# One float32 matmul in two column blocks in place of two fp32r matmuls with split operands, for the expert bias

## The chip, the cores and the metric

The kernel runs on one core of a Trainium2 chip. The metric is the device time of one execution in microseconds. Three runs of the kernel before gave 600.34, 600.61 and 601.12 us.

## What is computed

For a tensor x of 128 batches, 64 channels and 1024 positions, a state-space convolution is followed by a router that mixes expert biases, with a residual:

```python
y = irfft(rfft(u, 2 * L) * rfft(K, 2 * L))[..., :L] + u * D[:, None]     # u is x, K from the modes
y = y * (arange(L) < length[:, None, None])
logits = y.reshape(T, 1024) @ router_weight.T + router_bias              # T tokens, 64 experts
w, idx = top_k(softmax(logits), 8)
w_dense = zeros((T, 64)).at[arange(T)[:, None], idx].add(w)
out = x + y * w.sum(-1, keepdims=True) + w_dense @ expert_bias
```

A token is one batch and one channel; its 1024 positions are the router's features. The change touches the last line: the sum of the weights and the product with the expert bias.

## The kernel before, in words

The 64 channels are done in 32 groups (G) of two. In a group each engine runs a list that is written out by hand; four groups are unrolled (UNROLL), and hardware loops run over the middle ones. The stages of one group are spread over three: while group g is convolved, the router works on g - 1, and weight sum, bias and output are done for g - 2. Semaphores alone order the engines.

TensorE in group g (`group` of the tensor block) does: the first half of the convolution of the first channel (`convolve`, L1166); the logits of g - 1 (`logits`, L1219: eight float32 matmuls with weights of 64 columns, for even and odd chunks of positions in the two halves of the array's columns); the weight sum of g - 2 (`weight_sums`, L1249) and the first half of its bias (`bias`, L1262 and L1264); the transposes of the logits to tokens (`tokens`, L1228); `middle` (L1177) for the second channel; the second half of the first channel's convolution (L1166); the second half of the bias; the odd tiles of the second channel (`odds`); a filter (L1119); the transposes of the weights (`weights`, L1238); the even tiles (`evens`).

The eight router weights of a token come from VectorE and are written twice side by side (`weight2`), so their transpose (`weight_p`, in PSUM) has the 64 experts twice along the partitions. ScalarE copies it into `weight_t`, rounded to fp32r (L620). VectorE then replaces the lower 64 partitions by what the rounding lost (`low_weights`, L917). So one matmul over 128 rows adds high and low parts of the weights. The expert table stands twice along the partitions, too, and is split at the start into `ebt_hi` (ScalarE, L580) and `ebt_lo` (VectorE, L1021). For each 128 positions and 256 tokens (two channels) the bias is one matmul with `ebt_hi` and one with `ebt_lo` into `bias_p`; the weight sum is one matmul with a matrix of ones into `wsum_p`. VectorE multiplies the masked convolution by the weight sum (`scale`, L924) and adds the bias (`mix`, L933), each in two halves of four chunks, and GpSimd adds x (L401).

`bias` waits on the semaphore `mixed` before its first matmul, since both halves write the same PSUM region `bias_p`: the second half must wait until VectorE has added the first one. In one of four groups VectorE also builds the tables for the next eight filters (`make_tables`, L701 and after) ahead of that `mix`, and in another it reduces phases (`reduce_phases`, L685 and L687) ahead of the mask of the even tiles (`masked_evens`, L869).

The last group isn't paired with a next one: its two channels go through router, sum and bias one after the other (`last_logits` L1327, `last_weight_sum` L1350, `last_bias` L1369 and L1371, `last_low_weights` L976), the bias into the convolution's own PSUM region. For the second channel, x is placed there first by a matmul with the identity (`place_x`, L1359), and VectorE adds each half to the output (`last_mix`, L991).

Of the kernel before, what the change touches and what calls it, by code (L numbers as in the profile page):

```python
# [33 lines left out]
P = 128  # L34
# [33 lines left out]
def build(nc, x, x_rev, lens, modes, d_skip, router, router_bias, expert_bias, steps, offsets, l_index,  # L68
          identity, out):
    ctx = ExitStack()  # L70
    with ctx:
# [6 lines left out]
        def sem(name):  # L78
            return ctx.enter_context(nc.semaphore(name))
# [27 lines left out]
        rwt = sb("rwt", [P, NC, E])  # L107
        rbias = sb("rbias", [P, 1])
        ebt = sb("ebt", [P, L])
        ebt_hi = sb("ebt_hi", [P, L], F32R)  # L110
        ebt_lo = sb("ebt_lo", [P, L], F32R)
        ident = sb("ident", [P, P])
        ones = sb("ones", [P, P], F32R)
        logit_t = sb("logit_t", [P, 2 * B])
        token = sb("token", [P, 2, E])
# [7 lines left out]
        weight2 = sb("weight2", [P, 2, 2, E])  # L123
        weight_t = sb("weight_t", [P, 2 * B], F32R)
        weight_last = sb("weight_last", [P, 2 * B], F32R)

# [98 lines left out]
        weight_mm = sem("weight_mm")  # L225
        weight_hi_ready = sem("weight_hi_ready")
        weight_t_ready = sem("weight_t_ready")
        expert_hi_ready = sem("expert_hi_ready")
        expert_lo_ready = sem("expert_lo_ready")
        wsum_mm = sem("wsum_mm")  # L230
# [136 lines left out]
        def _(pool):  # L367
            nc.gpsimd.memset(zeros[:, :], 0.0).then_inc(zeros_made, 1)
            nc.gpsimd.memset(ones[:, :].bitcast(F32), 1.0).then_inc(zeros_made, 1)
            nc.gpsimd.memset(dsk[:, :], 0.0).then_inc(zeros_made, 1)  # L370
            nc.gpsimd.memset(tab_w[:, :, :], 0.0).then_inc(zeros_made, 1)
# [119 lines left out]
        def _(act):  # L491
# [87 lines left out]
            act.wait_ge(consts_loaded, 112)  # L579
            nc.scalar.activation(ebt_hi[:, :], ebt[:, :], ACT.Copy).then_inc(expert_hi_ready, 1)  # L580
            round_filter(1)
            sines(0, 4)

            def group(g, it, k):
# [30 lines left out]
                if there(g - 1) and there(g + 1):  # L615

                    act.wait_ge(weight_mm, g)
                    if not (isinstance(g, int) and g == 1):
                        act.wait_ge(bias_mm, 2 * (g - 1))
                    nc.scalar.activation(weight_t[:, :], weight_p, ACT.Copy).then_inc(weight_hi_ready, 1)  # L620

# [14 lines left out]
            def last_weights(j):  # L636

                act.wait_ge(weight_mm, G + j)
                nc.scalar.activation(weight_last[:, j * B:(j + 1) * B], last_weight_p[j], ACT.Copy)\
                  .then_inc(weight_hi_ready, 1)  # L640

            act.wait_ge(weight_mm, G - 1)
            act.wait_ge(bias_mm, 2 * (G - 2))
            nc.scalar.activation(weight_t[:, :], weight_p, ACT.Copy).then_inc(weight_hi_ready, 1)
            last_logits(0)
# [8 lines left out]
        def _(dve):  # L654
# [258 lines left out]

            def low_weights(g):

                dve.wait_ge(weight_hi_ready, g + 1)
                nc.vector.tensor_tensor(weight_t[E:P, :], weight_p[E:P, :], weight_t[E:P, :].bitcast(F32),  # L917
                                        ALU.subtract).then_inc(weight_t_ready, 1)

            def scale(g, k, half):  # L920
# [50 lines left out]

            def last_low_weights(j):

                cols = slice(j * B, (j + 1) * B)
                dve.wait_ge(weight_hi_ready, G + j)
                nc.vector.tensor_tensor(weight_last[E:P, cols], last_weight_p[j][E:P, :],  # L976
                                        weight_last[E:P, cols].bitcast(F32), ALU.subtract).then_inc(weight_t_ready, 1)

            def last_scale(j, c0, c1):
# [31 lines left out]
            def group(g, it, k):  # L1011
# [5 lines left out]
                if there(g + 1):  # L1017
                    split(g + 1, k + 1)
                if isinstance(g, int) and g == 0:
                    dve.wait_ge(expert_hi_ready, 1)  # L1020
                    nc.vector.tensor_tensor(ebt_lo[:, :], ebt[:, :], ebt_hi[:, :].bitcast(F32), ALU.subtract)\  # L1021
                      .then_inc(expert_lo_ready, 1)
                if there(g - 1):
# [30 lines left out]
                if tables_next and k == 0:  # L1054
                    reduce_phases(it + 1, 0, HB, *steady, steps=(0, 1))
                if there(g - 1):
                    low_weights(g - 1)
                if there(g + 2):
# [16 lines left out]
            weigh(G - 2)  # L1075
            low_weights(G - 2)
            masked(*last, 0, 1)
# [8 lines left out]
            masked(*last, 1, 1)  # L1086
            last_low_weights(0)

            last_scale(0, HALF, NC)
# [4 lines left out]
            last_mix(0, HALF, NC, 1, 1)  # L1094
            last_low_weights(1)
            last_mix(0, 0, HALF, 2, 1)
            last_scale(1, HALF, NC)
            last_mix(1, HALF, NC, 3, 2)
            last_scale(1, 0, HALF)
            last_mix(1, 0, HALF, 4, 3)  # L1100


        @block.tensor
        def _(pe):
# [127 lines left out]
            def weights(g):  # L1232
# [19 lines left out]
            def bias(g, half):  # L1252
                if isinstance(g, int) and g == 0 and half == 0:

                    pe.wait_ge(expert_lo_ready, 1)
                if not (isinstance(g, int) and g == 0 and half == 0):

                    pe.wait_ge(mixed, 2 * g + half)
# [19 lines left out]
            def group(g, it, k):  # L1278
# [66 lines left out]
            def last_weight_sum(j):  # L1345

                if j == 0:
                    pe.wait_ge(scaled, 2 * (G - 1))
                pe.wait_ge(weight_t_ready, G + j)
                nc.tensor.matmul(last_wsum_p[j], ones[:, :], weight_last[:, j * B:(j + 1) * B], start=True, stop=True)\  # L1350
                  .then_inc(wsum_mm, 1)

            def place_x():

                pe.wait_ge(x_loaded[(G - 1) % 2], 16 * (G // 2))
                pe.wait_ge(z_half, 4 * G)
                for half in range(2):
                    cs = slice(half * HALF, (half + 1) * HALF)
                    ins = nc.tensor.matmul(y[1][:, cs, :], ident[:, :], xs[(G - 1) % 2][:, cs, 1, :], start=True,  # L1359
                                           stop=False)  # L1360
                ins.then_inc(x_placed, 1)

            def last_bias(j, half):
# [15 lines left out]
            bias(G - 3, 0)  # L1379
            convolve(*last, 0, 0, begin=6)  # L1380
            logits(G - 2, UNROLL - 2)
            bias(G - 3, 1)
# [7 lines left out]
            last_logits(0)  # L1390
            convolve(*last, 1, 1, end=3)
            last_tokens(0)
            bias(G - 2, 1)
# [4 lines left out]
            last_tokens(1)  # L1398
            last_bias(0, 0)
            last_bias(0, 1)  # L1400
            place_x()
            last_weights(1)
            last_weight_sum(1)
            last_bias(1, 1)
            last_bias(1, 0)

# [48 lines left out]
```

## Time and profile before

| What | Time or share |
|---|---|
| median of three runs | 600.61 us |
| the profiled execution, its own time | 600.7 us |
| its span, first to last instruction | 598.6 us |
| TensorE matmuls | 566.4 us busy, 95% |
| VectorE | 474.9 us busy, 79% |
| ScalarE | 256.2 us busy, 43% |
| GpSimd | 211.6 us busy, 35% |
| bias, both matmuls (L1262, L1264) | 61.3 and 61.1 us busy |
| logits (L1219) | 60.4 us busy |
| weight sums (L1249) | 11.8 us busy |
| low parts of the weights on VectorE (L917) | 13.3 us busy |

Shares are of the span. Busy times of lines on TensorE may overlap, because a matmul's record begins before the one ahead of it has ended; the distance between starts says more than a duration. L1219 is line 1219 of the kernel before.

### The profile page before, as it was taken

To read this page: it belongs to the slowest core of one execution; us is meant where nothing else is said; L and a number is where in the kernel's file an instruction comes from. 1 tells how busy PE (TensorE), PEld (TensorE's weight loads), DVE (VectorE), ACT (ScalarE), POOL (GpSimd) and SP (SyncE) were. 2 spreads that over 40 slices of the span, in tenths; PEclk is the share of its full clock that TensorE was granted. 3 is DMA by queue.
4 is the path that set the end of the run, shared out by engine and by line. 5 is a ranking of instruction groups with operands and counts; after the bars stand their busy time and mean duration, and the time that the engine had idled before them with its cause. 6 is when DMAs were issued, how large, how long until landed. Compare 5 with 4: busy or idle time off the path is not lost.

```text
span 598.6 us, 11239 instructions
## 1 busy us (share of the span) xinstructions
PE 566.4 (95%) x3675; PEld 485.7 (81%) x3675; DVE 474.9 (79%) x942; ACT 256.2 (43%) x601; POOL 211.6 (35%) x127
## 2 busy tenths in 40 slices
PE   0688999999999999999999999999999999999995
PEld 0567888889888888888888888888888988888884
DVE  7867877888779887798778887798868987776775
ACT  4157433664265623654345632655226533332110
POOL 3300234443342445333343443413453332323424
PEclk9999999999999999999999999999999999999998
DMA  6268899999998999999989999989999999999743
GB/s 225 70 209 287 274 350 359 342 360 342 326 327 304 331 358 359 316 338 325 342 308 342 363 358 330 322 306 336 333 358 317 326 329 353 347 342 345 260 180 141
DMA packets 69784, 186.14 MB, mean 311 GB/s; under 512 B 8708, under 2 KB 40708, under 8 KB 57604
## 3 DMA queue, kind: packets, MB, share of 16 engines
q1 hardware_dynamic: 69764, 185.89, 89.4%
q8 instruction: 11, 0.18, 0.1%
q14 instruction: 9, 0.07, 0.0%
HBM read 151.14 MB, written 34.73 MB: 311 GB/s over the span
## 4 chain that ended last, share of the span: by engine, by line
PE 86%; DVE 7%; DMA 4%; issue 2%; ACT 1%; SPq 0%; DVEq 0%
PE y L1166 33%; PE y L1177 26%; PE bank_t L1219 9%; PE bias_p L1262 5%; PE bias_p L1264 5%; PE bank_s L1119 2%; DVE ph_int L685 2%; DMA us<-in_x_rev 2%; PE bank_s L1249 2%; PE bank_t L1238 2%; DMA toe<-filters 1%; PE bank_t L1228 1%; DVE zs L670 1%; DMA filters<-k_parts 1%; DVE zs L869 1%
## 5 line engine op out<-in xcount | busy, mean ns | idle before, releaser
L401 POOL TENSOR_TENSOR zs<-zs,xs 128x1024 f32<-128x1024 f32 x62 | 148.3, 2392 | 269.0 <-DVE zs L933 205.6
L1166 PE MATMUL y<-u_hi,toe 128*128 128x512 f32 x744 | 200.4, 345 | 0.0
L1166 PEld LDWEIGHTS y<-u_hi,toe 128*128 128x128 f32 x744 | 130.9, 189 | 10.0
L1166 PE MATMUL y<-u_lo,toe 128*128 128x384 f32 (+1 forms) x372 | 128.2, 353 | 0.0
L1177 PE MATMUL y<-u_hi,toe_g 128*128 128x512 f32 x480 | 119.0, 321 | 0.0
L1177 PEld LDWEIGHTS y<-u_hi,toe_g 128*128 128x128 f32 x480 | 85.6, 189 | 4.9
L878 DVE TENSOR_TENSOR zs<-y,mask 128x512 f32<-128x512 f32 x68 | 46.7, 687 | 41.7 <-PE y L1166 41.7
L933 DVE TENSOR_TENSOR zs<-zs,bias_p 128x1024 f32<-128x1024 f32 x62 | 75.3, 1214 | 5.1 <-PE bias_p L1264 5.1
L848 DVE TENSOR_TENSOR u_lo<-us,u_hi 128x2048 fp32r<-128x2048 f32 x32 | 77.3, 2416 | 0.9 <-ACT u_hi L497 0.9
L1177 PE MATMUL y<-u_lo,toe_g 128*128 128x512 f32 x240 | 77.1, 321 | 0.0
L497 ACT ACTIVATE u_hi<-us 128x2048 fp32r<-128x2048 f32 x32 | 61.4, 1917 | 34.9 <-PE y L1177 32.5
L1166 PEld LDWEIGHTS y<-u_lo,toe 128*128 128x128 f32 x372 | 70.1, 188 | 7.5
L924 DVE TENSOR_TENSOR zs<-zs,bank_s 128x1024 f32<-128x1024 f32 x62 | 75.1, 1212 | 0.5 <-PE bank_s L1249 0.5
L411 POOL TENSOR_TENSOR pairs<-us 128x512 f32<-128x512 f32 x30 | 38.4, 1280 | 90.2 <-DVE s_lo L855 90.2
L1219 PE MATMUL bank_t<-zs,rwt 128*64 128x256 f32 x496 | 60.4, 385 | 2.5 <-DVE zs L869 1.3
L560 ACT ACTIVATE k_parts<-bank_s 34x128 fp32r<-34x128 f32 x32 | 8.7, 271 | 124.5 <-DVE bank_s L837 113.4
L1262 PE MATMUL bias_p<-weight_t,ebt_hi 128*128 128x256 f32 x248 | 61.3, 281 | 0.1
L1264 PE MATMUL bias_p<-weight_t,ebt_lo 128*128 128x256 f32 x248 | 61.1, 280 | 0.0
L1177 PE MATMUL y<-s_hi,toe_f 128*128 128x512 f32 (+1 forms) x240 | 60.9, 326 | 0.0
L1219 PEld LDWEIGHTS bank_t<-zs,rwt 128*64 128x64 f32 x496 | 32.9, 136 | 27.7 <-issue 8.8
L1262 PEld LDWEIGHTS bias_p<-weight_t,ebt_hi 128*128 128x128 f32 x248 | 46.7, 188 | 2.0 <-DVE zs L933 0.4
L1264 PEld LDWEIGHTS bias_p<-weight_t,ebt_lo 128*128 128x128 f32 x248 | 46.6, 188 | 1.2
(159 smaller groups left out, 785.2 us busy)
## 6 DMA issues: line engine op xcount, KB each, us to landing
us<-in_x_rev SPq DMA_DIRECT2D x32, 1024.0 KB, 9.1
toe_g<-filters SPq DMA_DIRECT2D x32, 1024.0 KB, 11.4
xs<-in_x SPq DMA_DIRECT2D x32, 1024.0 KB, 11.1
toe<-filters SPq DMA_DIRECT2D x31, 1024.0 KB, 7.1
out_dram<-zs SPq DMA_DIRECT2D x31, 1024.0 KB, 5.8
toe_f<-filters SPq DMA_DIRECT2D x60, 256.0 KB, 9.1
filters<-k_parts SPq DMA_DIRECT2D x32, 34.0 KB
out_dram<-zs SPq DMA_DIRECT2D x2, 512.0 KB, 2.7
```

The lines of the kernel that those rows point to most:

```text
L401: nc.gpsimd.tensor_tensor(zs[k % 4][:, cs, :, :], zs[k % 4][:, cs, :, :], xs[k % 2][:, cs, :, :], ALU.add).then_inc(final, 1)
L411: nc.gpsimd.tensor_tensor(pairs[j][:, :, :], us[k % 2][:, 0::2, j, :], us[k % 2][:, 1::2, j, :], ALU.add).then_inc(s_ready[j], 1)
L497: nc.scalar.activation(u_hi[k % 2][:, :, :, :], us[k % 2][:, :, :, :], ACT.Copy)\
L848: nc.vector.tensor_tensor(u_lo[k % 2][:, :, :, :], us[k % 2][:, :, :, :], u_hi[k % 2][:, :, :, :].bitcast(F32), ALU.subtract)\
L878: nc.vector.tensor_tensor(zs[k][:, cs, j, :], y[j][:, cs, :], mask[:, cs, :], ALU.mult)\
L924: nc.vector.tensor_tensor(zv, zv, wsum_p.unsqueeze(1).broadcast_to([P, HALF, 2 * B]), ALU.mult)\
L933: nc.vector.tensor_tensor(zv, zv, bias_p[:, :, :, :].rearrange("p t q n -> p q t n"), ALU.add)\
L1166: ins = nc.tensor.matmul(y[j][:, lo:hi, :], tiles[k % 2][:, part, d * P:(d + 1) * P], u[:, lo - d:hi - d, j, :], start=(n == 0), stop=(n = ...
L1177: ins = nc.tensor.matmul(into[:, d:HALF, :], tile(part, d), moving[:, 0:HALF - d, :], start=first and n == 0, stop=n == len(work) - 1, ski ...
L1219: ins = nc.tensor.matmul(logit_p[odd * E:(odd + 1) * E, :], rwt[:, 2 * q + odd, :], zs[k % 4][:, 2 * q + odd, :, :], start=(q == 0), stop= ...
L1262: nc.tensor.matmul(bias_p[:, odd, q, :], ebt_hi[:, cols], weight_t[:, :], start=True, stop=False)
L1264: ins = nc.tensor.matmul(bias_p[:, odd, q, :], ebt_lo[:, cols], weight_t[:, :], start=False, stop=True)
```

## The change

The weights are no longer rounded and split: `weight_t` and `weight_last` are float32 and hold ScalarE's copy, and VectorE's subtraction goes. The expert table is no longer split, either: its float32 form is used, and its lower 64 rows, which meet the second copy of the weights, are zeros. A matmul with 128 output rows becomes two, one for each 64 columns of the array. The matrix of ones for the weight sum becomes one of 0.5 in float32, as the weights stand there twice. The wait on `mixed` is taken out of `bias` and put earlier: before the weight sum for the first half, and before the last two matmuls of the convolution for the second half. In the last group `last_bias` takes all eight chunks in one go with one signal at the end.

```diff
+        halves = sb("halves", [P, E])
...
-        weight_t = sb("weight_t", [P, 2 * B], F32R)
-        weight_last = sb("weight_last", [P, 2 * B], F32R)
+        weight_t = sb("weight_t", [P, 2 * B])
+        weight_last = sb("weight_last", [P, 2 * B])
...
+            nc.gpsimd.memset(halves[:, :], 0.5)
...
-            nc.scalar.activation(ebt_hi[:, :], ebt[:, :], ACT.Copy).then_inc(expert_hi_ready, 1)
...
-                    nc.scalar.activation(weight_t[:, :], weight_p, ACT.Copy).then_inc(weight_hi_ready, 1)
+                    nc.scalar.activation(weight_t[:, :], weight_p, ACT.Copy).then_inc(weight_t_ready, 1)
...
-                    nc.vector.tensor_tensor(ebt_lo[:, :], ebt[:, :], ebt_hi[:, :].bitcast(F32), ALU.subtract)\
-                      .then_inc(expert_lo_ready, 1)
...
-                if there(g - 1):
-                    low_weights(g - 1)
...
-            last_low_weights(0)
...
-            last_low_weights(1)
...
-            last_mix(1, 0, HALF, 4, 3)
+            last_mix(1, 0, HALF, 4, 2)
...
+            def bias_free(g, half):
+
+                if not (isinstance(g, int) and g == 0 and half == 0):
+                    pe.wait_ge(mixed, 2 * g + half)
+
             def weight_sums(g):
 
+                bias_free(g, 0)
...
-                nc.tensor.matmul(wsum_p, ones[:, :], weight_t[:, :], start=True, stop=True)\
-                  .then_inc(wsum_mm, 1)
+
+                for side in range(2):
+                    ins = nc.tensor.matmul(wsum_p[side * E:(side + 1) * E, :], halves[:, 0:E], weight_t[:, :],
+                                           start=True, stop=True)
+                ins.then_inc(wsum_mm, 1)
 
             def bias(g, half):
...
                 for q in range(2):
                     for odd in range(2):
-                        cols = bass.ts(4 * half + 2 * q + odd, P)
-                        nc.tensor.matmul(bias_p[:, odd, q, :], ebt_hi[:, cols], weight_t[:, :],
-                                         start=True, stop=False)
-                        ins = nc.tensor.matmul(bias_p[:, odd, q, :], ebt_lo[:, cols], weight_t[:, :],
-                                               start=False, stop=True)
+                        for side in range(2):
+                            at = (4 * half + 2 * q + odd) * P + side * E
+                            ins = nc.tensor.matmul(bias_p[side * E:(side + 1) * E, odd, q, :], ebt[:, at:at + E],
+                                                   weight_t[:, :], start=True, stop=True)
                 ins.then_inc(bias_mm, 1)
...
                 elif not (isinstance(g, int) and g == 0):
-                    convolve(g, it, k, 0, 1)
+                    if there(g - 2):
+                        convolve(g, it, k, 0, 1, end=22)
+                        bias_free(g - 2, 1)
+                        convolve(g, it, k, 0, 1, begin=22)
+                    else:
+                        convolve(g, it, k, 0, 1)
...
-                chunks = range(half * HALF, (half + 1) * HALF)
-                for n, c in enumerate(chunks):
-                    nc.tensor.matmul(y[j][:, c, :], ebt_hi[:, bass.ts(c, P)], weight_last[:, cols],
-                                     start=(j == 0 and n == 0), stop=False)
-                    ins = nc.tensor.matmul(y[j][:, c, :], ebt_lo[:, bass.ts(c, P)], weight_last[:, cols],
-                                           start=False, stop=(n == HALF - 1))
-                if j or half:
-                    ins.then_inc(bias_mm, 1)
+                for n in range(HALF):
+                    for bank in range(2):
+                        for side in range(2):
+                            at = (HALF * bank + n) * P + side * E
+                            ins = nc.tensor.matmul(y[j][side * E:(side + 1) * E, HALF * bank + n, :],
+                                                   ebt[:, at:at + E], weight_last[:, cols], start=(j == 0),
+                                                   stop=True, skip_group_check=(j == 1))
+                ins.then_inc(bias_mm, 1)
...
-        "expert_bias": np.concatenate([eb, eb], axis=0),
+        "expert_bias": np.concatenate([eb, np.zeros_like(eb)], axis=0),
```

## Rows read from the trace of the kernel before

**Rows 1.** The page: engines' busy time, and the shares of the last chain.
```profile
PE 566.4 (95%) x3675; PEld 485.7 (81%) x3675; DVE 474.9 (79%) x942; ACT 256.2 (43%) x601; POOL 211.6 (35%) x127
...
PE 86%; DVE 7%; DMA 4%; issue 2%; ACT 1%; SPq 0%; DVEq 0%
```

**Rows 2.** Stretches: length, busy of five engines, granted clock, DMA share, GB/s.
```profile
48.00:202.00 154.00, 152.97 (x998) 131.67 (x994) 124.21 (x229) 77.24 (x178) 54.80 (x28) 1.00 0.95 330
...
271.00:566.00 295.00, 294.33 (x1927) 254.15 (x1927) 235.53 (x429) 124.25 (x290) 108.57 (x53) 1.00 0.95 332
```

**Rows 3.** Waits of TensorE: us in total, times, longest.
```profile
PE bank_s L1119 <- DVE tab_w L713: 19.7, 1, 19.7
...
PE bank_t L1219 <- DVE zs L869: 1.3, 6, 0.2
...
PE bank_t L1350 <- DVE weight_last L976: 0.7, 1, 0.7
```

**Rows 4.** Timeline of TensorE, logits to tokens: start, us, line, operands, count.
```profile
305.61 0.40 PE L1166 MATMUL y<-u_hi,toe 128*128 128x512 f32 x1
305.93 1.95 PE L1219 MATMUL bank_t<-zs,rwt 128*64 128x256 f32 x16
307.81 0.39 PE L1249 MATMUL bank_s<-weight_t,ones 128*128 128x256 f32 x1
308.04 0.28 PE L1262 MATMUL bias_p<-weight_t,ebt_hi 128*128 128x256 f32 x1
...
308.98 0.38 PE L1228 MATMUL bank_t<-ident,logit_t 128*128 128x128 f32 x2
```

**Rows 5.** Groups by form: count, busy us, mean ns of one, idle before.
```profile
L1262 PE MATMUL bias_p<-weight_t,ebt_hi 128*128 128x256 f32 x248 | 61.3, 281 | 0.1
L1219 PE MATMUL bank_t<-zs,rwt 128*64 128x256 f32 x496 | 60.4, 385 | 2.5 <-DVE zs L869 1.3 <-DVE zs L878 1.2
...
L1238 PE MATMUL bank_t<-ident,weight 128*128 128x128 f32 x62 | 13.6, 301 | 0.0
...
L917 DVE TENSOR_TENSOR weight_t<-bank_t,weight_t 64x256 fp32r<-64x256 f32 x31 | 13.3, 428 | 17.3 <-ACT weight_t L620 15.4 <-ACT weight_t L644 1.7
...
L701 DVE TENSOR_TENSOR tab_v<-sn,ex 128x512 f32<-128x512 f32 x7 | 4.8, 686 | 0.0
```

**Rows 6.** Timeline of TensorE in three narrow windows inside those logits.
```profile
306.20 0.39 PE L1219 MATMUL bank_t<-zs,rwt 128*64 128x256 f32 x2
...
306.42 0.39 PE L1219 MATMUL bank_t<-zs,rwt 128*64 128x256 f32 x2
...
307.50 0.39 PE L1219 MATMUL bank_t<-zs,rwt 128*64 128x256 f32 x2
```

**Rows 7.** Timeline of TensorE, second half of a bias, first and next.
```profile
315.76 0.28 PE L1262 MATMUL bias_p<-weight_t,ebt_hi 128*128 128x256 f32 x1
...
316.70 0.39 PE L1177 MATMUL y<-u_hi,toe_g 128*128 128x512 f32 x1
316.93 0.39 PE L1177 MATMUL y<-u_lo,toe_g 128*128 128x512 f32 x1
```

**Rows 8.** Timeline: mixes of VectorE in two groups, a late convolution record of one.
```profile
210.26 1.22 DVE L933 TENSOR_TENSOR zs<-zs,bias_p 128x1024 f32<-128x1024 f32 x1
...
211.37 0.44 PE L1166 MATMUL y<-u_lo,toe 128*128 128x512 f32 x1
...
312.26 1.22 DVE L933 TENSOR_TENSOR zs<-zs,bias_p 128x1024 f32<-128x1024 f32 x1
```

**Rows 9.** Timeline around logits that wait for the mask of the even tiles.
```profile
322.76 0.67 DVE L869 SCALAR_TENSOR_TENSOR zs<-y,mask 128x512 f32<-128x512 f32 x1
...
322.87 0.40 PE L1166 MATMUL y<-u_hi,toe 128*128 128x512 f32 x1
323.49 0.87 PE L1219 MATMUL bank_t<-zs,rwt 128*64 128x256 f32 x6 [0.22 <-DVE zs L869]
```

**Rows 10.** Timeline of the tail: second weight sum, and an add of the bias.
```profile
592.03 0.33 PE L1350 MATMUL bank_t<-weight_last,ones 128*128 128x128 f32 x1 [0.70 <-DVE weight_last L976]
...
593.35 0.69 DVE L991 TENSOR_TENSOR zs<-zs,y 128x512 f32<-128x512 f32 x1
```

More of the change, by code:

```diff
@@ L109, in build @@
         ebt = sb("ebt", [P, L])
-        ebt_hi = sb("ebt_hi", [P, L], F32R)
-        ebt_lo = sb("ebt_lo", [P, L], F32R)
         ident = sb("ident", [P, P])
         ones = sb("ones", [P, P], F32R)
+        halves = sb("halves", [P, E])
         logit_t = sb("logit_t", [P, 2 * B])
@@ L225, in build @@
         weight_mm = sem("weight_mm")
-        weight_hi_ready = sem("weight_hi_ready")
         weight_t_ready = sem("weight_t_ready")
-        expert_hi_ready = sem("expert_hi_ready")
-        expert_lo_ready = sem("expert_lo_ready")
         wsum_mm = sem("wsum_mm")
@@ L639, in last_weights @@
                 nc.scalar.activation(weight_last[:, j * B:(j + 1) * B], last_weight_p[j], ACT.Copy)\
-                  .then_inc(weight_hi_ready, 1)
+                  .then_inc(weight_t_ready, 1)
             act.wait_ge(weight_mm, G - 1)
             act.wait_ge(bias_mm, 2 * (G - 2))
-            nc.scalar.activation(weight_t[:, :], weight_p, ACT.Copy).then_inc(weight_hi_ready, 1)
+            nc.scalar.activation(weight_t[:, :], weight_p, ACT.Copy).then_inc(weight_t_ready, 1)
             last_logits(0)
@@ L912, in weigh @@
                                                ALU.is_equal, ALU.mult).then_inc(kept_step, 1)
[L914 to L918, printed above, removed]
             def scale(g, k, half):
@@ L970, in last_weigh @@
                   .then_inc(weights_ready, 1)
[L972 to L977, printed above, removed]
             def last_scale(j, c0, c1):
@@ L1018, in group @@
                     split(g + 1, k + 1)
-                if isinstance(g, int) and g == 0:
-                    dve.wait_ge(expert_hi_ready, 1)
-                    nc.vector.tensor_tensor(ebt_lo[:, :], ebt[:, :], ebt_hi[:, :].bitcast(F32), ALU.subtract)\
-                      .then_inc(expert_lo_ready, 1)
                 if there(g - 1):
@@ L1075, in _ @@
             weigh(G - 2)
-            low_weights(G - 2)
             masked(*last, 0, 1)
@@ L1248, in weight_sums @@
                 pe.wait_ge(weight_t_ready, g + 1)
-                nc.tensor.matmul(wsum_p, ones[:, :], weight_t[:, :], start=True, stop=True)\
-                  .then_inc(wsum_mm, 1)
+                for side in range(2):
+                    ins = nc.tensor.matmul(wsum_p[side * E:(side + 1) * E, :], halves[:, 0:E], weight_t[:, :],
+                                           start=True, stop=True)
+                ins.then_inc(wsum_mm, 1)
             def bias(g, half):
[L1253 to L1258, printed above, removed]
                 for q in range(2):
                     for odd in range(2):
-                        cols = bass.ts(4 * half + 2 * q + odd, P)
-                        nc.tensor.matmul(bias_p[:, odd, q, :], ebt_hi[:, cols], weight_t[:, :],
-                                         start=True, stop=False)
-                        ins = nc.tensor.matmul(bias_p[:, odd, q, :], ebt_lo[:, cols], weight_t[:, :],
-                                               start=False, stop=True)
+                        for side in range(2):
+                            at = (4 * half + 2 * q + odd) * P + side * E
+                            ins = nc.tensor.matmul(bias_p[side * E:(side + 1) * E, odd, q, :], ebt[:, at:at + E],
+                                                   weight_t[:, :], start=True, stop=True)
                 ins.then_inc(bias_mm, 1)
@@ L1349, in last_weight_sum @@
                 pe.wait_ge(weight_t_ready, G + j)
-                nc.tensor.matmul(last_wsum_p[j], ones[:, :], weight_last[:, j * B:(j + 1) * B], start=True, stop=True)\
-                  .then_inc(wsum_mm, 1)
+                for side in range(2):
+                    ins = nc.tensor.matmul(last_wsum_p[j][side * E:(side + 1) * E, :], halves[:, 0:E],
+                                           weight_last[:, j * B:(j + 1) * B], start=True, stop=True)
+                ins.then_inc(wsum_mm, 1)
             def place_x():
@@ L1359, in place_x, with last_bias @@
                     ins = nc.tensor.matmul(y[1][:, cs, :], ident[:, :], xs[(G - 1) % 2][:, cs, 1, :], start=True,
-                                           stop=False)
+                                           stop=True)
                 ins.then_inc(x_placed, 1)
-            def last_bias(j, half):
+            def last_bias(j):
                 pe.wait_ge(weight_t_ready, G + j)
                 cols = slice(j * B, (j + 1) * B)
-                chunks = range(half * HALF, (half + 1) * HALF)
-                for n, c in enumerate(chunks):
-                    nc.tensor.matmul(y[j][:, c, :], ebt_hi[:, bass.ts(c, P)], weight_last[:, cols],
-                                     start=(j == 0 and n == 0), stop=False)
-                    ins = nc.tensor.matmul(y[j][:, c, :], ebt_lo[:, bass.ts(c, P)], weight_last[:, cols],
-                                           start=False, stop=(n == HALF - 1))
-                if j or half:
-                    ins.then_inc(bias_mm, 1)
+                for n in range(HALF):
+                    for bank in range(2):
+                        for side in range(2):
+                            at = (HALF * bank + n) * P + side * E
[3 more added lines that the diff above has]
+                ins.then_inc(bias_mm, 1)
             last = (G - 1, G // UNROLL - 1, UNROLL - 1)
@@ L1380, in _ @@
             convolve(*last, 0, 0, begin=6)
+            bias_free(G - 3, 1)
             logits(G - 2, UNROLL - 2)
@@ L1391, in _ @@
             convolve(*last, 1, 1, end=3)
+            bias_free(G - 2, 1)
             last_tokens(0)
@@ L1398, in _ @@
             last_tokens(1)
-            last_bias(0, 0)
-            last_bias(0, 1)
+            last_bias(0)
             place_x()
@@ L1403, in _ @@
             last_weight_sum(1)
-            last_bias(1, 1)
-            last_bias(1, 0)
+            last_bias(1)
 def kernel(x, itok_B_78_3631, L0_cond_log_dt, L0_cond_C, L0_cond_log_A_real, L0_cond_A_imag, L0_cond_D,
```

## The prediction

> **What bounds the kernel now.** I read the page first: TensorE is busy for 95% of the span, and the chain of work that ended last lies on it for 86% [rows 1]. Then the busy time by stretches, because a share over the whole span hides the head and the tail. From 48 to 566 us TensorE is busy for 152.97 us of 154 and for 294.33 of 295, at a granted clock of 1.00 [rows 2]. There is no free time in the loop. Other work is hidden behind TensorE only as long as it doesn't make TensorE wait. Its own waits in the loop are small: the router's logits wait six times for 0.2 us on VectorE [rows 3]. VectorE has 474.9 us of work in a span of 598.6 us. So the question is how long the changed matmuls occupy the array, to a tenth of a microsecond per group, and what VectorE gives back is nearly worthless.
>
> **How a matmul's time is read.** The ends of matmul records are modelled and the records overlap, so I go by starts. Two kinds matter. The bias records on full array width (fp32r, 256 columns) start 0.117 us apart: eight of them from 308.04 to 308.98 [rows 4]. The logits are what the changed matmuls will look like: float32, weights of 64 columns, two blocks of the array that are addressed alternately, 256 moving columns. The code issues eight per group, and the trace has 16 records a group (496 in 31 groups) [rows 5]: each float32 matmul is two records. They start in pairs, at 306.20, 306.42 and so on to 307.50, which is six steps of 0.217 us [rows 6]. So the two blocks do run together, but a pair takes nearly twice as long as one fp32r record. One product for 128 output rows costs two pairs, 0.43 us, in the logits' form, against two fp32r records, 0.235 us, today.
>
> **Step 1, weight sum and first half of the bias.** Now: one record for the sum (0.12 us, once its weights are in) and eight for the bias (0.94): 1.06 us. After: two matmuls for the sum and eight for the bias, 10 pairs at 0.217: 2.17 us. They follow the logits, which use the 64-column blocks already; the way back to full width, now between logits and sum, moves behind the bias and costs the same. Added: 1.11 us a group.
>
> **Step 2, second half.** Now: eight records, 315.76 to 316.70, 0.94 us, between two convolutions on full width [rows 7]. After: eight pairs, 1.74 us, plus a change of array shape on the way in and on the way out, which this place doesn't have today. In: the last convolution record starts at 305.61 and should take 0.23 (as from 316.70 to 316.93 [rows 7]), the logits start at 305.93, so 0.09 is lost; their first pair takes 0.27 in place of 0.217, 0.05 more: 0.14 us. Out: the last pair starts at 307.50 and is through at 307.72, the sum starts at 307.81, and the next record follows 0.23 later in place of 0.117: 0.09 and 0.11, 0.20 us [rows 4, 6]. After the change this half takes 1.74 + 0.34 = 2.08 us. Added: 1.14 us a group.
>
> The rows show that the array loses time when its blocks change shape. The Trainium skill has this as a rule (TensorEngine Tiling (Array Packing), Key Properties): a change of tiling mode drains the engine, a change of tile alone does not. It speaks against putting a blocked bias between two full-width convolutions. By it the second half loses 0.34 us a group; were switching free, 31 groups would take 10.5 us less.
>
> **Sum of the loop.** Steps 1 and 2 run once for each of 31 groups (248 records of the high parts, eight a group [rows 5]); the last two groups are ordered otherwise, but change shape in all as often more. 31 x (1.11 + 1.14) = 69.8 us. All of it is on the path, since nothing in the loop has a gap to take it. The unknown in it is the switch: 0 to 0.5 us a group (taking both ends of it at 0.25, a little over the larger observed), so 59 to 75 us; I take 0.34, as these rows are the same kind of switch.
>
> **Step 3, the moved wait.** The wait for VectorE's mix of the first half now stands before the last two convolution records. Behind it on TensorE is everything: the rest of the convolution, the bias, the odd tiles. Usually the mix is long done: one ends at 312.26 + 1.22 = 313.48 [rows 8], more than 2 us before its bias at 315.76 [rows 7]. In seven of the groups, those in which VectorE builds the next tables ahead of the mix (x7 [rows 5]), it ends at 210.26 + 1.22 = 211.48, while the record that will now wait starts at 211.37 [rows 8]. It needs its weights first (about 0.12 us) and the signal, so it starts near 211.7: 0.35 us lost, 7 times, 2.5 us. VectorE starts this chain on the tokens, which come later by the same amount as the convolution behind them, so the distance stays. Bounds: 0 to 0.5 us each.
>
> **Step 4, the low parts are gone.** The subtraction on VectorE (0.428 us, x31 [rows 5]) goes. It lies near the end of a group and is hidden, but for six groups in which the reduction of phases delays it: there the mask of the even tiles ends at 322.76 + 0.67 = 323.43 and the logits start at 323.49, though TensorE could have started at 322.87 + 0.23 + 0.09 = 323.19 [rows 9]. Without the 0.43 us this wait of 0.30 vanishes: 6 x 0.30 = 1.8 us gained. Weights ready earlier bring nothing else: TensorE asks for them much later. The split of the table at the head (a copy on ScalarE, a subtraction on VectorE) lies beside work of TensorE, and goes at no gain; what could be gained is at most 0.2 us. GpSimd's one more memset lies in a head in which TensorE waits 19.7 us for VectorE's tables [rows 3]; hidden.
>
> **Step 5, the tail.** A bias of the last group has 16 matmuls of 128 columns, now one record each; they become 32 records in 16 pairs. At half the columns a pair should take 0.11 us, as a record takes now, so the work is as long as before; two switches add 0.3 us ahead of the placing of x. The wait of 0.7 us on VectorE for the low part [rows 3] shrinks to what ScalarE needs, by my estimate to half, which cancels that. But the first half's add on VectorE, at 593.35 [rows 10], has started when half of the bias was done. One signal now stands for both halves, which comes about 2.1 us behind the sum's start (592.03 [rows 10]), at 594.2. Two more steps of VectorE and the store stand behind it, so the end moves by 0.85 us. Bounds 0 to 1.2.
>
> **Total.** 69.8 + 2.5 - 1.8 + 0.85 = 71.3 us on the profiled execution of 600.7 us, which is within 0.02% of the median of 600.61. Forecast: 672 us. The bounds of the terms give 59 - 1.8 = 57 at the low end (658 us) and 75 + 3.5 + 1.2 = 80 at the high end (681 us). For the high end switches well dearer than those of the rows, every stall and no gain would have to come together; I put it at 678.
>
> **Rivals.**
> *The two blocks don't run together* when both read the same moving columns, as the two sides of the bias do and the logits' blocks don't. Then records follow one another: 20 x 0.217 - 1.06 = 3.28 and 16 x 0.217 + 0.34 - 0.94 = 2.87, 6.15 a group, 191 us, 792 us in all. Nothing in the trace shows a shared operand in two blocks, and the logits' pairs [rows 6] say only that two blocks with operands of their own do. Chance 0.04.
> *A shared operand is cheaper*, and a pair takes what an fp32r record takes now, 0.117. Then the halves cost 0.11 and 0.34 more, 14 us, 615 us. Chance 0.03.
> *The block matmul is one record, not two*, and so faster. The transposes of the weights are float32 too and have 62 records for 62 instructions [rows 5]. Place: the same 18 pairs become nine. Price at 0.217: (5 x 0.217 - 1.06) + (4 x 0.217 + 0.34 - 0.94) = 0.30 a group, still 9 us slower; with 0.117 as well it is 9 x 0.117 + 0.34 - 2.00 = -0.61 a group, 19 us faster, 582 us. It decides from a pitch of 0.184 us downward (9 p + 0.34 = 2.00); with two records the pitch would have to fall below 0.092, under that of an fp32r record. Against it: the logits are ordinary matmuls, as the new ones are, and have two. Chance 0.03 on the faster side.
> *The change doesn't reach the path*: TensorE had hidden slack and the time stays near 600. Against it are the busy stretches [rows 2]. Chance 0.01.
>
> **How the numbers follow.** My forecast has 0.89; nearly all of it lies in 658 to 678, and the rivals lie outside, so the range holds about 0.86. A measurement of this kernel can tell about 0.2% from no change. Faster: 0.03; within 0.2%: 0.01; slower: the forecast, both slow rivals and the rest, 0.96.
>
> **What would show it.** The bias group on TensorE has 32 records a group (992 in all) that start in pairs 0.217 us apart; weight sums go to 124 records. The distance from one weight sum to the next grows by 2.25 us. The second half from first record to next convolution takes 2.1 us. Waits of the logits on VectorE vanish in the groups that had them, and the seven table groups show a gap of 0.35 us before the last two convolution records. TensorE stays at 95% or above with the clock at 1.00, VectorE's busy time falls by some 15 us while the span grows. A pitch other than 0.217, unpaired starts, or a loop in which TensorE has gaps would make it wrong.

## The result, and the profile after

The changed kernel takes 669.18 us (median of four runs, 668.99 to 669.74), the kernel before 600.68 on the same chip: 1.114 times as long, 95% interval 1.112 to 1.116. The forecast was 672 us, 658 to 678.

The first lines of the page after, to set beside [rows 1], and the waits of TensorE, to set beside [rows 3]:

```profile
PE 635.2 (95%) x4302; PEld 496.8 (74%) x4302; DVE 460.7 (69%) x908; ACT 255.4 (38%) x600; POOL 211.3 (32%) x128
...
PE 92%; DVE 4%; DMA 2%; ACT 1%; issue 0%; SPq 0%; DVEq 0%; ACTq 0%
PE y L1140 32%; PE y L1151 26%; PE bias_p L1241 17%; PE bank_t L1193 9%; PE bank_s L1231 2%; PE bank_t L1202 2%; PE bank_t L1212 2%; PE bank_s L1093 2%; DMA toe<-filters 1%; DVE zs L667 1%; PE y L1355 1%; DVE zs L661 0%; DVE zs L664 0%; DMA md<-in_modes 0%; PE y L1115 0%
```

```profile
PE bank_s L1093 <- DVE tab_w L710: 19.9, 1, 19.9
PE bank_s L1093 <- DVE tab_w L715: 1.9, 1, 1.9
PE y L1115 <- DMA toe<-filters: 1.3, 2, 0.9
PE bank_t L1193 <- DVE zs L875: 1.2, 1, 1.2
...
PE bank_t L1193 <- DVE zs L924: 0.3, 1, 0.3
```

TensorE has 68.8 us more work (566.4 before), the span 68.6 more (598.6 before). VectorE has 14 us less, of which TensorE got back only the six waits of the logits for the mask of the even tiles: they are gone from the list. A wait for the mix (L924) that the kernel before doesn't have has come in; the second experiment comes back to it. The bias is now 17% of the last chain; its two lines had 10% before. In the loop TensorE is as full as it was, at the same clock, and DMA has fallen from 0.95 to 0.86:

```profile
48.00:620.00 572.00, 571.39 (x3862) 448.16 (x3859) 399.88 (x725) 232.86 (x543) 185.97 (x92) 1.00 0.86 299
```

The timeline of TensorE from the last convolution records to the tokens answers to [rows 4], and three narrow windows inside the bias to [rows 6]:

```profile
336.31 0.39 PE L1140 MATMUL y<-u_hi,toe 128*128 128x512 f32 x1
336.63 1.95 PE L1193 MATMUL bank_t<-zs,rwt 128*64 128x256 f32 x16
338.41 0.60 PE L1231 MATMUL bank_s<-weight_t,halves 128*64 128x256 f32 x4
338.84 1.90 PE L1241 MATMUL bias_p<-weight_t,ebt 128*64 128x256 f32 x16
340.67 0.44 PE L1202 MATMUL bank_t<-ident,logit_t 128*128 128x128 f32 x2
340.86 0.48 PE L1151 MATMUL y<-s_hi,toe_f 128*128 128x512 f32 x1
...
339.06 0.39 PE L1241 MATMUL bias_p<-weight_t,ebt 128*64 128x256 f32 x2
...
339.27 0.39 PE L1241 MATMUL bias_p<-weight_t,ebt 128*64 128x256 f32 x2
...
340.35 0.39 PE L1241 MATMUL bias_p<-weight_t,ebt 128*64 128x256 f32 x2
```

The bias has 16 records a half and they start in pairs, six steps of 0.216 us from 339.06 to 340.35: the logits' pitch to a hundredth, although both blocks read the same moving columns. The second half answers to [rows 7]:

```profile
347.29 0.40 PE L1140 MATMUL y<-u_hi,toe 128*128 128x512 f32 x1
347.61 1.95 PE L1241 MATMUL bias_p<-weight_t,ebt 128*64 128x256 f32 x16
349.49 0.50 PE L1151 MATMUL y<-u_hi,toe_g 128*128 128x512 f32 x1
349.83 0.39 PE L1151 MATMUL y<-u_lo,toe_g 128*128 128x512 f32 x1
...
357.87 0.60 PE L1231 MATMUL bank_s<-weight_t,halves 128*64 128x256 f32 x4
```

From the last convolution record ahead of it to the second one behind it (349.83) are 2.54 us, against 1.40 before (0.23 + 0.94 + 0.23): 1.14 more. Between the logits' start and the tokens' are 4.04 us against 3.05, and the record behind the tokens starts another 0.06 later: 1.05 more. The weight sums of two groups start 357.87 - 338.41 = 19.46 us apart. This distance is called the period from here on. In the seven groups in which VectorE builds tables (the table groups) it is 19.67. Before, it was 17.26, and 17.55 in the six groups with the wait for the mask, in which VectorE reduces phases (the phases groups).

### The profile page after: what moved, and what is told of

It reads as the page before. It is cut to its first block, busy times and chain, and to the rows that moved or that the text cites. A ratio compares the mean times of both kernels' runs of the same rounds, so it can differ in the third digit from the quotient of the medians.

```text
span 667.2 us, 12491 instructions
## 1 busy us (share of the span) xinstructions
PE 635.2 (95%) x4302; PEld 496.8 (74%) x4302; DVE 460.7 (69%) x908; ACT 255.4 (38%) x600; POOL 211.3 (32%) x128
## 4 chain that ended last, share of the span: by engine, by line
PE 92%; DVE 4%; DMA 2%; ACT 1%; issue 0%; SPq 0%; DVEq 0%; ACTq 0%
PE y L1140 32%; PE y L1151 26%; PE bias_p L1241 17%; PE bank_t L1193 9%; PE bank_s L1231 2%; PE bank_t L1202 2%; PE bank_t L1212 2%; PE bank_s L1093 2%; DMA toe<-filters 1%; DVE zs L667 1%; PE y L1355 1%; DVE zs L661 0%; DVE zs L664 0%; DMA md<-in_modes 0%; PE y L1115 0%
## 5 line engine op out<-in xcount | busy, mean ns | idle before, releaser
L1151 PE MATMUL y<-u_hi,toe_g 128*128 128x512 f32 x480 | 122.3, 328 | 0.0
L1241 PE MATMUL bias_p<-weight_t,ebt 128*64 128x256 f32 x992 | 119.1, 382 | 0.0
L1241 PEld LDWEIGHTS bias_p<-weight_t,ebt 128*64 128x64 f32 x992 | 68.5, 137 | 42.3 <-issue 10.8
L924 DVE TENSOR_TENSOR zs<-zs,bias_p 128x1024 f32<-128x1024 f32 x62 | 75.5, 1217 | 31.0 <-PE bias_p L1241 31.0
L597 ACT ACTIVATE escore<-token,neg_max 128x64 f32<-128x64 f32 x62 | 21.1, 340 | 87.2 <-DVE neg_max L893 87.2
L1151 PEld LDWEIGHTS y<-u_lo,toe_g 128*128 128x128 f32 x240 | 45.3, 189 | 2.7
```

What stands on the lines that cost most here:

```text
L597: ins = nc.scalar.activation(escore[:, j, :], token[:, j, :], ACT.Exp, bias=neg_max[:, j:j + 1], accum_out=esum[:, j:j + 1])
L924: nc.vector.tensor_tensor(zv, zv, bias_p[:, :, :, :].rearrange("p t q n -> p q t n"), ALU.add)\
L1151: ins = nc.tensor.matmul(into[:, d:HALF, :], tile(part, d), moving[:, 0:HALF - d, :], start=first and n == 0, stop=n == len(work) - 1, ski ...
L1241: ins = nc.tensor.matmul(bias_p[side * E:(side + 1) * E, odd, q, :], ebt[:, at:at + E], weight_t[:, :], start=True, stop=True)
```

## The experiments

### Float32 at full width

```diff
-                        for side in range(2):
-                            at = (4 * half + 2 * q + odd) * P + side * E
-                            ins = nc.tensor.matmul(bias_p[side * E:(side + 1) * E, odd, q, :], ebt[:, at:at + E],
-                                                   weight_t[:, :], start=True, stop=True)
+                        at = (4 * half + 2 * q + odd) * P
+                        ins = nc.tensor.matmul(bias_p[:, odd, q, :], ebt[:, at:at + P], weight_t[:, :],
+                                               start=True, stop=True)
```

The weight sum and the last group's matmuls were widened in the same way.

> The changed kernel with its float32 matmuls over the full width of the array: one matmul with 128 weight columns in place of two blocks of 64, everything else as changed. My theory (each float32 product costs two records of 0.216 us whether it is split into two blocks or not, and the second half of the bias pays 0.29 to 0.34 us a group for going into blocks and out again): the period falls from 19.46 to about 19.15 us, the time from 669.2 to about 660. Rival 1, changing the shape of the array is free: 669, no change. Rival 2, two blocks side by side are what makes float32 as cheap as it is: a full-width product then costs four records, 3.9 us a group more, near 790.

Measured: 659.71 us, 1.098 times the kernel before (1.096 to 1.100). The timeline of its second half and of two weight sums:

```profile
343.94 0.39 PE L1140 MATMUL y<-u_hi,toe 128*128 128x512 f32 x1
344.17 1.89 PE L1237 MATMUL bias_p<-weight_t,ebt 128*128 128x256 f32 x8
345.71 0.58 PE L1151 MATMUL y<-u_hi,toe_g 128*128 128x512 f32 x1
346.13 0.39 PE L1151 MATMUL y<-u_lo,toe_g 128*128 128x512 f32 x1
...
335.11 0.70 PE L1230 MATMUL bank_s<-weight_t,halves 128*128 128x256 f32 x2
...
354.27 0.70 PE L1230 MATMUL bank_s<-weight_t,halves 128*128 128x256 f32 x2
```

Eight records do what 16 did in pairs. The stretch that took 2.54 us takes 2.19 (343.94 to 346.13), the period is 19.16. So two blocks of 64 columns buy nothing for a product with 128 output rows: a pair of records takes as long as one full-width record. What they cost is the change of shape, 0.30 us a group after what the first half pays on its way out of the logits' blocks, 9.5 us in all. Both rivals of this run fall.

### The wait where it was

```diff
             def weight_sums(g):
-                bias_free(g, 0)
...
             def bias(g, half):
+                bias_free(g, half)
...
-                        convolve(g, it, k, 0, 1, end=22)
-                        bias_free(g - 2, 1)
-                        convolve(g, it, k, 0, 1, begin=22)
+                    convolve(g, it, k, 0, 1)
```

> The changed kernel with the wait for VectorE's mix put back to just before the bias's first matmul of each half. My theory (the moved wait costs only in the seven groups with tables, 0.21 us each): their period falls from 19.67 to 19.46 us, 1.5 us in all, about 667.7 us. Rival, the moved wait or the break in the convolution costs something in every group: every period falls, and the time by 5 us or more.

Measured: 667.31 us (667.22 to 667.86; ratio 1.111, 1.109 to 1.113), 1.9 us under the changed kernel. The table groups' period of 19.67 us is 19.46 here, that of the other groups of the loop is unchanged. First the changed kernel around the wait in a table group (VectorE's mix, then TensorE's last convolution records and the bias), then this one in the same group:

```profile
150.69 1.21 DVE L924 TENSOR_TENSOR zs<-zs,bias_p 128x1024 f32<-128x1024 f32 x1
...
151.68 0.27 PE L1140 MATMUL y<-u_hi,toe 128*128 128x128 f32 x1
151.96 0.50 PE L1140 MATMUL y<-u_lo,toe 128*128 128x512 f32 x1
152.30 0.40 PE L1140 MATMUL y<-u_hi,toe 128*128 128x512 f32 x1
152.62 1.08 PE L1241 MATMUL bias_p<-weight_t,ebt 128*64 128x256 f32 x8
```

```profile
152.01 0.27 PE L1140 MATMUL y<-u_hi,toe 128*128 128x128 f32 x1
152.12 0.44 PE L1140 MATMUL y<-u_lo,toe 128*128 128x512 f32 x1
152.40 0.40 PE L1140 MATMUL y<-u_hi,toe 128*128 128x512 f32 x1
152.73 1.08 PE L1241 MATMUL bias_p<-weight_t,ebt 128*64 128x256 f32 x8
```

With the moved wait the record at 151.96 starts 0.06 us after the mix's end (151.90), 0.28 behind its predecessor in place of 0.11, and the next one 0.34 behind it in place of 0.28: 0.22 us by the bias's start, in seven groups.

It costs at one more place. In the lists of the last groups the moved wait stands directly before the logits of the next to last group, and there the mix ends at 630.28 + 1.22 = 631.50, behind the start of the last convolution record and 0.05 us ahead of the logits:

```profile
630.28 1.22 DVE L924 TENSOR_TENSOR zs<-zs,bias_p 128x1024 f32<-128x1024 f32 x1 [0.58 <-PE bias_p L1241]
...
630.88 0.40 PE L1140 MATMUL y<-u_hi,toe 128*128 128x512 f32 x1
631.55 1.95 PE L1193 MATMUL bank_t<-zs,rwt 128*64 128x256 f32 x16 [0.28 <-DVE zs L924]
```

The logits follow that record by 0.67 us; with the wait put back they follow it by 0.33 (629.98 to 630.31). So the moved wait costs 7 x 0.22 + 0.34 = 1.9 us, the whole difference, and nothing in the other groups of the loop.

### Four blocks of 64 by 64

```diff
-                            ins = nc.tensor.matmul(bias_p[side * E:(side + 1) * E, odd, q, :], ebt[:, at:at + E],
-                                                   weight_t[:, :], start=True, stop=True)
+                            rows = slice(odd * E, (odd + 1) * E)
+                            ins = nc.tensor.matmul(bias_p[side * E:(side + 1) * E, odd, q, :], ebt[rows, at:at + E],
+                                                   weight_t[rows, :], start=True, stop=True)
...
-        "expert_bias": np.concatenate([eb, np.zeros_like(eb)], axis=0),
+        "expert_bias": np.concatenate([eb, eb], axis=0),
```

The last group's bias was changed in the same way.

> The changed kernel with the bias in four 64x64 blocks: the table stands twice along the partitions again, the upper copy of weights and table serves the even chunk and the lower copy the odd chunk, which writes another PSUM bank; no rows of zeros. The weight sum stays as changed. My theory (a block pair costs 0.216 us because 64 of the 128 rows do no work; four blocks run together): four steps of 0.216 in place of eight per half, with one more change of shape per group (0.15 to 0.2): about 1.55 us less a group, 669.2 - 48 = 621 us. Rival, blocks with different rows don't run together: eight steps stay and the extra change of shape comes on top, about 674 us.

Measured: 619.70 us, 1.032 times the kernel before (1.030 to 1.034), 49.5 us under the changed kernel. Its second half, and two narrow windows inside it:

```profile
324.86 1.09 PE L1242 MATMUL bias_p<-weight_t,ebt 64*64 64x256 f32 x16
325.88 0.50 PE L1151 MATMUL y<-u_hi,toe_g 128*128 128x512 f32 x1
...
325.12 0.40 PE L1242 MATMUL bias_p<-weight_t,ebt 64*64 64x256 f32 x4
...
325.34 0.40 PE L1242 MATMUL bias_p<-weight_t,ebt 64*64 64x256 f32 x4
```

Four records start together, with the same step of 0.22 us. The period is 17.90, 1.56 less than after the change. So half of the time of the changed kernel's bias matmuls went to rows of zeros. With all rows at work float32 costs four steps a half, 0.86 us, less than the 0.94 of the kernel before; it is still slower, by the changes of shape (from the convolution record ahead of the half to the second one behind it are 1.69 us, 1.40 before) and by the weight sum.

### High part of the table alone, in the kernel before

```diff
-                        nc.tensor.matmul(bias_p[:, odd, q, :], ebt_hi[:, cols], weight_t[:, :],
-                                         start=True, stop=False)
-                        ins = nc.tensor.matmul(bias_p[:, odd, q, :], ebt_lo[:, cols], weight_t[:, :],
-                                               start=False, stop=True)
+                        ins = nc.tensor.matmul(bias_p[:, odd, q, :], ebt_hi[:, cols], weight_t[:, :],
+                                               start=True, stop=True)
```

The last group's bias was changed in the same way.

> The kernel before without the matmuls with the low part of the expert table, in the loop and in the last group (the low part of the table is left out of the result). My theory (the loop is bound by TensorE alone, so what its matmuls take is what the time takes): 8 records of 0.117 us less a group, 0.94 x 31 = 29 us, and 1 us in the tail, so about 571 us. Rival, DMA is nearly as long as TensorE in the loop (0.95 to 0.98 of it busy): the gain stops at about 20 us, 580 us or more, and TensorE starts to wait for filters and inputs.

Measured: 573.91 us, 0.957 of the kernel before (0.954 to 0.959): 26.8 us less, not 30. Of the 28 periods of the loop 16 are 16.3 us, as they should be; the other 12 are 16.7 to 16.85. The waits of TensorE's weight loads (us in total, times, longest) say why; beside them stand a wait of ScalarE and the stretch of the loop:

```profile
PEld bank_t L1219 <- DVE zs L869: 6.5, 12, 0.7
PEld bank_t L1219 <- issue: 6.4, 18, 0.4
PEld bias_p L1262 <- DVE zs L933: 4.4, 7, 0.9
...
ACT u_hi L497 <- DMA us<-in_x_rev: 31.4, 18, 2.4
...
48.00:540.00 492.00, 488.68 (x3130) 415.73 (x3125) 413.57 (x758) 232.15 (x544) 185.34 (x93) 1.00 0.99 347
```

DMA is 0.99 busy, but TensorE waits for no transfer in the loop. It waits for VectorE: in the six phases groups for the mask of the even tiles, as in the kernel before and a little longer (six of the 12 waits in that row, 0.73 us each; the other six are of 0.35, which the logits' weight load stands idle in groups without a wait, too), and, new, in six of the seven table groups for the mix. The seventh wait for the mix is in the last group. My expectation left out that less work on TensorE brings these two waits nearer. The rival, DMA, is not what makes the 16.7, but it has begun to show: ScalarE's step that makes `u_hi` waits for its input 18 times, and in five groups of the loop VectorE's `u_lo`, which needs `u_hi`, then waits for ScalarE. The table group in which this took 0.74 us ahead of the mix has the longest period, 16.85.

### Without the subtraction on VectorE, in the kernel before

```diff
-                    nc.scalar.activation(weight_t[:, :], weight_p, ACT.Copy).then_inc(weight_hi_ready, 1)
+                    nc.scalar.activation(weight_t[:, :], weight_p, ACT.Copy).then_inc(weight_t_ready, 1)
...
-                if there(g - 1):
-                    low_weights(g - 1)
```

> The kernel before without VectorE's subtraction for the low part of the weights, in the loop and in the last group; the low parts of the weights are left out of the result (the table's lower copy is zeros and the ones are halves, so that the second copy of the weights is not counted twice). TensorE's work is the same. My theory (the subtraction lies on the path only in the six groups whose logits wait for the mask of the even tiles): the long period goes from 17.55 to about 17.26 us, the others stay, 1.8 us less, 598.9 us. Rival 1, VectorE's 13.3 us are on no path: 600.7, no change. Rival 2, VectorE limits the loop: 5 us less or more.

Measured: 598.53 us, 0.9961 of the kernel before (0.9947 to 0.9974), 2.3 us less. Every period is 17.26 us. VectorE's list and the logits in the group of [rows 9]:

```profile
321.81 0.67 DVE L869 SCALAR_TENSOR_TENSOR zs<-y,mask 128x512 f32<-128x512 f32 x1
...
322.50 0.40 PE L1161 MATMUL y<-u_hi,toe 128*128 128x512 f32 x1
322.83 1.95 PE L1214 MATMUL bank_t<-zs,rwt 128*64 128x256 f32 x16
```

The mask ends at 322.48, ahead of the last convolution record, and the logits follow that record by 0.33 us where it was 0.62 (322.87 to 323.49 [rows 9]). So this part of the change is worth 2 us by itself, 1.9 of them in the loop, as counted, though VectorE lost 13.3 us of work.

### Two tries at the waits of VectorE

On top of the high part alone, first both pieces of VectorE's list were put later, then the tables alone, without the subtraction:

```diff
-                if tables_next and k == 2:
-                    make_tables(it + 1, 0, HB, *steady)
...
                 if there(g - 2):
                     mix(g - 2, k - 2, 0)
+                if tables_next and k == 2:
+                    make_tables(it + 1, 0, HB, *steady)
...
-                if tables_next and k == 0:
-                    reduce_phases(it + 1, 0, HB, *steady, steps=(0, 1))
...
                     masked(g, it, k, 1, 1)
+                if tables_next and k == 0:
+                    reduce_phases(it + 1, 0, HB, *steady, steps=(0, 1))
```

> The kernel with the high part of the expert table alone (573.9 us; the low part of the table is left out), with two pieces of VectorE's list put later: the building of the tables behind the first mix, the first reduction of phases behind the mask of the even tiles. Theory (the periods of 16.7 us that replaced 16.32 there come from these two pieces ahead of work that TensorE waits for, and DMA, 0.99 busy, is not yet the bound): nearly all periods at 16.3, about 568.5 us. Rival, DMA is the bound at 0.99: the waits move to filters or inputs and the time stays near 573.

> The kernel with the high part of the expert table alone, without VectorE's subtraction for the low part of the weights, and with the building of the tables behind the first mix; the reduction of phases stays where it was (low parts of table and weights are left out of the result). Theory (the reduction, when moved, came in the way of the scale that the filters wait for; the tables alone can move, and the phases' wait goes with the subtraction): periods of 16.3 with at most 16.5 in the table groups, 567 to 569 us. Rival 1, DMA at 0.99 is the bound: 572 us or more. Rival 2, the tables are needed where they stood: the table groups keep 16.7 us or more, 571 us or more.

Measured: both pieces later, 578.38 us (0.963 of the kernel before; 0.962 to 0.965), so 4.5 us worse than leaving them; tables later and no subtraction, 573.37 us (0.954; 0.953 to 0.956), only 0.5 us under the high part alone, which the intervals don't tell apart. One row of the waits of TensorE for each, in this order:

```profile
PE bank_s L1119 <- DVE zs L924: 7.8, 7, 1.2
```

```profile
PE bank_s L1114 <- DVE zs L924: 3.8, 7, 0.6
```

In the table groups the filter's matmul now waits for the second `scale` (L924), which stands behind the tables in VectorE's list; it is VectorE that it waits for, not a transfer. The tables were needed where they stood, or the scale ahead of them (no run has that order); moving them past the mix moved the wait from the bias to the filter (periods of 17.6 and 16.94 us in six of the seven table groups, where it was 16.7). With both pieces later, the group ahead of each of these six rises to 16.48 as well. The phases groups are at 16.33 in both. I expected neither 578 nor the place; of the second run I expected 567 to 569 us, and its rival 2 came (the time of its rival 1 fits as well, but the wait is for VectorE). The last kernel has the lowest time of the study, 95.4% of the kernel before; it leaves the low parts of table and weights out.

## Why the prediction was right, and where it was off

- *What bounds the loop* was right, in both directions: 68.8 us more matmul time gave 68.6 us more span, and 0.94 us less a group gave 0.94 us less in every group that had no other wait.
- *Step 2, the second half*: 1.14 us a group forecast, 1.14 measured. That includes the change of array shape on the way in and out, whose price of 0.34 was read off the logits. By the Trainium skill (TensorEngine Tiling (Array Packing), Key Properties) a change of tiling mode drains the engine. The trace agrees that a change costs time: at full width the stretch takes 0.35 us less, with the pitch unchanged at 0.216. That the lost time is a drain, no run shows.
- *Step 1, the first half*: 1.11 forecast, 1.05 measured. The pairs were right; the way out of the blocks was taken over at the price it had ahead of the weight sum, 0.20. Ahead of the tokens' transposes it costs 0.16: the first token record starts 0.10 after the last pair is through (340.35 + 0.22 to 340.67), and what follows comes 0.06 later. The rest is the pitch, 0.216 in place of 0.217. Over 31 groups that is 1.9 us, the largest single error.
- *Step 3, the moved wait*: right for the seven table groups in place and number, but oversized: 0.35 forecast, 0.22 measured. I had added a weight load and a signal behind the mix's end, 0.22 us in all; the record started 0.06 us after it and lost 0.06 more behind it. An eighth place was left out, the logits of the next to last group, where the wait costs 0.34. Together it is 1.9 us, against 2.5 forecast, and the run with the wait put back shows it by itself.
- *Step 4*: six waits of 0.30 us vanish, as forecast, and the subtraction alone, taken out of the kernel before, is worth 1.9 us in the loop (1.8 forecast) and 0.3 in the tail, which the forecast counts in Step 5.
- *Step 5, the tail*: measured from the last logits, the placing of x starts 0.26 us later (0.3 forecast), the second weight sum then starts as far from them as before (6.18 us, 6.20 before), and the last add comes 0.96 us later (0.85 forecast), because the one signal for both halves holds back the first add. The rows of the tail after are the second sum and the two adds; the first add waits 1.13 us for the bias:

```profile
659.75 0.44 PE L1333 MATMUL bank_t<-weight_last,halves 128*64 128x128 f32 x4 [0.37 <-ACT weight_last L636]
...
662.05 0.69 DVE L975 TENSOR_TENSOR zs<-zs,y 128x512 f32<-128x512 f32 x1 [1.13 <-PE y L1355]
...
663.37 0.69 DVE L975 TENSOR_TENSOR zs<-zs,y 128x512 f32<-128x512 f32 x1
```

Summed with what was measured: 31 x 2.19 + 7 x 0.22 + 0.34 - 6 x 0.30 + 0.96 = 68.9 us, where the spans differ by 68.6 (667.2 - 598.6). The 0.3 left over is in the next to last group: the second half of its bias follows a transpose, and the stretch from that transpose to the third convolution record behind the bias grew by 0.79 us (579.51 to 581.37 before, 646.45 to 649.10 after) and not by 1.14. Of what was to show it, two numbers were off: the period grew by 2.20 us, not 2.25, by the miss in Step 1; and I gave 2.1 us from the second half's first record to the next convolution, where the 0.14 us of the way in lies ahead of that record, and the rows show 1.88.

Of the rivals, the two about a shared moving operand are settled by the pitch, 0.216 us with a shared operand as without. The one about single records fell with 992 records for 496 matmuls:

```profile
L1241 PE MATMUL bias_p<-weight_t,ebt 128*64 128x256 f32 x992 | 119.1, 382 | 0.0
```

Why float32 costs twice what the split operands did can be put in one sentence with the runs: a float32 product of 256 columns takes two records of 0.216 us, with half of the rows on zeros, while the split form puts the weights' high and low parts on the two halves of the rows and needs two records of 0.117. The Trainium skill counts four passes for a true float32 product, of each operand's high and low part with each of the other (FP8 and Floating Point Precision, TensorE Precision Notes). By that, an estimate from the page, 4 x 256 columns at 2.4 GHz, one in a cycle, are 0.427 us, against 0.43 in the trace. One in a cycle is near what the fp32r convolutions show: 512 columns step by 0.23 us [rows 7], and would take 0.21. No run shows the passes themselves. If they are four, the kernel before computes the same four products with two of them side by side on the rows.

## What to carry to other kernels

On a TensorE that is full, count records and their pitch between starts, not matmuls or busy time: a form that the kernel already uses elsewhere (here the logits) gives the pitch of a new one to a hundredth of a microsecond. Blocks pay only where the rows and columns that they free do other work, and each stay between full-width matmuls costs a change of shape both ways (0.34 to 0.35 us here). Work taken from an engine that isn't the bound is worth only the waits that it ends, and work moved in its list should be followed to every wait behind its new place, not only to the one that it leaves. A wait that is moved has a price at each place where the list now has it, in the first and last groups too.

## What the runs showed beyond that

Four 64 by 64 blocks, two on each half of the rows with their own PSUM bank, run together at the pitch of a single full-width float32 record (0.216 us a step for one, two or four records). I had put that as my theory only from the pairs of the logits. And DMA at 0.99 busy in the loop brought no wait of TensorE on a transfer there, though I had named it as the rival. It did bring waits on other engines: ScalarE waited for its input, and VectorE for ScalarE.
